# Layer-norm statistics of three layers moved from SBUF to a PSUM bank

## The diff under test

The statistics of layers 1 and 2, and of layer 3 for groups 0 to 5, are written by `bn_stats` to the first six columns of the slot's bank `ring[g]`, and read there. Those of layer 0, and of layer 3 for groups 6 and 7, stay in SBUF. The variance instruction signals by itself (`var_ready`), and `power` waits for it alone; `mean_scale` and `norm3` wait for the mean's own signal. Layer 0 has no mean instruction any more: its norm on GpSimd subtracts the mean as `bn_stats` wrote it. Stages 5 and 11, the next to write the bank, wait for the mean's signal (`nm_ready`) in place of the residual sum's (`y_ready`), but for stage 5 of the last group.

```diff
+        def stats(l, g, k):
+            if l == 0:
+                return stats0[g]
+            return late_stats3[g] if l == 3 and k >= GROUPS - 2 else ring[g][:, 0:6]
...
             def s5(g, kn, first=False):
...
                 if not first:
-                    pe.wait_ge(y_ready[3][g], kn)
+                    if kn == GROUPS - 1:
+                        pe.wait_ge(y_ready[3][g], kn)
+                    else:
+                        pe.wait_ge(nm_ready[3], count(g, kn - 1))
...
             def s11(g, k, last=False):
...
                 if not last:
-                    pe.wait_ge(y_ready[1][g], k + 2)
+                    pe.wait_ge(nm_ready[1], count(g, k + 1))
...
             def power(l, g, k):
                 n = 4 if l == 0 else 2
-                pool.wait_ge(nm_ready[l], count(g, k))
+                pool.wait_ge(var_ready[l], count(g, k))
...
             def mean_scale(l, g, k):
+                pool.wait_ge(nm_ready[l], count(g, k))
...
             def norm0(g, k):
...
-                    last = ts(nodes(X1[g])[:, t, :], nodes(X0[g])[:, t, :], nmean[0][g][:, t:t + 1], rstd[0][g][:, t:t + 1],
-                              ALU.add, ALU.mult)
+                    last = ts(nodes(X1[g])[:, t, :], nodes(X0[g])[:, t, :], stats0[g][:, 3 * t + 1:3 * t + 2],
+                              rstd[0][g][:, t:t + 1], ALU.subtract, ALU.mult)
...
             def statistics(l, g, k, last=False):
                 dve.wait_ge(y_ready[l][g], k + 1)
-                nc.vector.bn_stats(stats[l][g][:, :], by_turns(x3(g, last) if l == 3 else X[l][g])).then_inc(st_ready[l], 1)
+                nc.vector.bn_stats(stats(l, g, k), by_turns(x3(g, last) if l == 3 else X[l][g])).then_inc(st_ready[l], 1)
...
-                ts(powin[l][g][:, 0:2], stats[l][g][:, 2:6:3], 1.0 / F, EPS, ALU.mult, ALU.add)
-                ts(nmean[l][g][:, :], stats[l][g][:, 1:6:3], -1.0, None, ALU.mult).then_inc(nm_ready[l], 1)
+                ts(powin[l][g][:, 0:2], stats(l, g, k)[:, 2:6:3], 1.0 / F, EPS, ALU.mult, ALU.add).then_inc(var_ready[l], 1)
+                if l == 0:
+                    return
+                ts(nmean[l][g][:, :], stats(l, g, k)[:, 1:6:3], -1.0, None, ALU.mult).then_inc(nm_ready[l], 1)
```

More of the change, by code:

```diff
@@ L98, in build @@
         bv_sb = sb("bv_sb", [P, 2])
-        stats = [narrow(f"stats{l}_", 6) for l in range(4)]
-        nmean = [narrow(f"nmean{l}_", 2) for l in range(4)]
+        stats0, late_stats3 = narrow("stats0_", 6), narrow("late_stats3_", 6)
+        nmean = {l: narrow(f"nmean{l}_", 2) for l in (1, 2, 3)}
         powin = [narrow(f"powin{l}_", 4) for l in range(4)]
@@ L128, in build @@
         st_ready = [sem(f"st{l}_ready") for l in range(4)]
-        nm_ready = [sem(f"nm{l}_ready") for l in range(4)]
+        var_ready = [sem(f"var{l}_ready") for l in range(4)]
+        nm_ready = {l: sem(f"nm{l}_ready") for l in (1, 2, 3)}
         rstd_ready = [sem(f"rstd{l}_ready") for l in range(4)]
@@ L949, in first_power @@
             def first_power(g):
-                pool.wait_ge(nm_ready[0], g + 1)
+                pool.wait_ge(var_ready[0], g + 1)
                 tt(rstd[0][g][:, 0:2], powin[0][g][:, 0:2], minus_half[:, 0:2], ALU.pow).then_inc(rstd_ready[0], 1)
@@ L1309, in norm3 @@
             def norm3(g, k):
+                dve.wait_ge(nm_ready[3], count(g, k))
                 dve.wait_ge(rstd_ready[3], count(g, k))
```

## What the kernel has to compute

```python
def _layernorm(x, axis=-1, eps=1e-05):
    m = jnp.mean(x, axis=axis, keepdims=True)
    v = jnp.var(x, axis=axis, keepdims=True)
    return (x - m) / jnp.sqrt(v + eps)
...
    x = _layernorm(x + _L0_gnn_ref(...))   # (adj @ (x W + b)) / degree
    x = _layernorm(x + _L1_gnn_ref(...))   # relu(adj @ x @ W) * mask
    x = _layernorm(x + _L2_gnn_ref(...))   # relu(D (adj + I) D @ x @ W + bias)
    x = _layernorm(x + _L3_gnn_ref(...))   # attention transition, three hops, relu
```

## Baseline

| | before |
|---|---|
| median of 3 runs | 549.9 us |
| the profiled execution's own time | 550.79 us |
| its span in the profile | 549.0 us |
| TensorE matmul busy | 530.6 us (97%), granted clock 0.996 |
| VectorE busy | 491.6 us (90%), 1191 instructions |
| ScalarE busy | 418.2 us (76%) |
| GpSimd busy | 456.1 us (83%), 574 instructions |
| longest wait in total | GpSimd's power for VectorE's mean, 50.8 us in 53 waits |

### One profiled run, no edit

One profiled execution on the slowest core, in us unless ns is written; L12 is line 12 of the kernel. 1 busy time (PEld: TensorE's weight loads), 2 busy tenths in 40 slices (PEclk: granted clock), 3 DMA queues, 4 the chain that ended last, 5 costly groups with the idle time before them and its releaser, 6 DMA issues.

```text
span 549.0 us, 11692 instructions
## 1 busy us (share of the span) xinstructions
PE 530.6 (97%) x4064; PEld 505.8 (92%) x4064; DVE 491.6 (90%) x1191; ACT 418.2 (76%) x927; POOL 456.1 (83%) x574
## 2 busy tenths in 40 slices
PE   7899999999999999999999999999998999999993
PEld 7799999999999999999999999999998999999883
DVE  5998989989799898999899998998979988899877
ACT  6578797678968789596977879767896677965675
POOL 4898999979997899988999799997999878871264
PEclk9999999999999999999999999999999999999998
DMA  9823013240223301342032501324013210100004
GB/s 319 266 78 135 1 39 116 93 139 2 59 97 136 96 20 40 98 161 70 19 104 91 173 2 39 115 78 155 1 49 108 96 59 1 59 21 2 0 1 153
DMA packets 25258, 45.19 MB, mean 82 GB/s; under 512 B 3184, under 2 KB 3824, under 8 KB 25200
## 3 DMA queue, kind: packets, MB, share of 16 engines
q1 hardware_dynamic: 25056, 44.19, 24.5%
q10 hardware_dynamic: 144, 0.26, 0.1%
HBM read 36.05 MB, written 8.39 MB: 81 GB/s over the span
## 4 chain that ended last, share of the span: by engine, by line
PE 64%; DVE 26%; issue 4%; ACT 3%; POOL 3%; DMA 1%; POOLq 0%; DVEq 0%
PE pair L293 33%; PE ring L283 9%; PE ring L284 8%; PE ring L285 8%; DVE stats_ L1223 4%; DVE nod_lo L1263 3%; DVE P L1293 3%; DVE ring L1301 3%; PE ring L362 3%; DVE X L1307 2%; DVE alpha_lo L1241 2%; DVE nmean_ L1231 1%; DVE X L1254 1%; DVE powin_ L1230 1%; POOL xT_lo L981 1%
## 5 line engine op out<-in xcount | busy, mean ns | idle before, releaser
L947 POOL TENSOR_TENSOR rstd_<-powin_,minus_half 128x2 f32<-128x2 f32 (+1 forms) x124 | 104.2, 842 | 51.5 <-DVE nmean_ L1231 50.8
L668 ACT ACTIVATE X<-X,nmr_,rstd_ 128x256 f32<-128x256 f32 x190 | 102.6, 594 | 36.1 <-POOL nmr_ L964 35.9
L1223 DVE BATCH_NORM_STATS2 stats_<-X 128x6 f32<-128x512 f32 x128 | 89.7, 705 | 0.8
L585 ACT ACTIVATE fea_hi<-ring 128x512 fp32r<-128x512 f32 x96 | 55.9, 597 | 40.3 <-PE ring L285 33.1
L283 PE MATMUL ring<-adj_hi,nod_lo 128*128 128x256 f32 x256 | 74.1, 289 | 3.2 <-DVE nod_lo L1258 1.5
L283 PE MATMUL ring<-W_hi,fea_lo 128*128 128x256 f32 x256 | 71.9, 281 | 0.7 <-DVE fea_lo L1215 0.7
L1215 DVE TENSOR_TENSOR fea_lo<-ring,fea_hi 128x512 fp32r<-128x512 f32 x96 | 63.7, 681 | 9.8 <-ACT fea_hi L585 9.5
L284 PE MATMUL ring<-adj_lo,nod_hi 128*128 128x256 f32 x256 | 71.4, 279 | 0.0
L285 PE MATMUL ring<-adj_hi,nod_hi 128*128 128x256 f32 x256 | 71.4, 279 | 0.0
L285 PE MATMUL ring<-W_hi,fea_hi 128*128 128x256 f32 x256 | 71.2, 278 | 0.0
L284 PE MATMUL ring<-W_lo,fea_hi 128*128 128x256 f32 x256 | 71.2, 278 | 0.0
(11 more groups left out here) (123 smaller groups left out, 1902.7 us busy)
## 6 DMA issues: line engine op xcount, KB each, us to landing
adj_in<-adjT_dram SPq DMA_DIRECT2D x64, 256.0 KB, 3.3
xT_in<-xT_dram SPq DMA_DIRECT2D x32, 256.0 KB, 3.7
X<-x_dram SPq DMA_DIRECT2D x32, 256.0 KB, 2.7
out_dram<-X SPq DMA_DIRECT2D x32, 256.0 KB, 2.0
P<-wk_dram SPq DMA_DIRECT2D x3, 256.0 KB, 4.1
P<-w_dram SPq DMA_DIRECT2D x2, 256.0 KB, 4.8
X<-bk_dram SPq DMA_DIRECT2D x3, 128.0 KB, 4.3
P<-w_dram ACTq DMA_DIRECT2D x1, 256.0 KB, 3.7
```

The source lines that it names most:

```text
L585: return nc.scalar.activation(dst, src, ACT.Copy)
L668: half = nc.scalar.activation(nodes(target)[:, t, :], nodes(source)[:, t, :], ACT.Identity, scale=rstd[l][g][:, t:t + 1], bias=nmr[l][g][: ...
L947: tt(rstd[l][g][:, 0:n], powin[l][g][:, 0:n], minus_half[:, 0:n], ALU.pow).then_inc(rstd_ready[l], 1)
L1223: nc.vector.bn_stats(stats[l][g][:, :], by_turns(x3(g, last) if l == 3 else X[l][g])).then_inc(st_ready[l], 1)
```

## Forecast, written ahead of the run

The prediction took TensorE to bound the middle of the kernel, with VectorE nearly as full. From 549.9 us it took 2.4 us for six rounds and 1 us for the last groups, and added 0.5 us: 547.0 us, between 543.0 and 551.0 us.

## Measured

Slower: a run takes 6.1% more time than it did.

| | before | after |
|---|---|---|
| median | 550.86 us (6 runs, 549.21 to 553.1) | 584.74 us (6 runs, 584.03 to 586.11) |
| span in the profile | 549.0 us | 582.3 us |
| TensorE busy, granted clock | 530.6 us, 0.996 | 545.2 us, 0.992 |
| VectorE busy | 491.6 us, 1191 instructions | 481.8 us, 1159 instructions |
| GpSimd busy | 456.1 us | 493.3 us |

The ratio is 1.0606, with a 95% interval of 1.0576 to 1.0637: slower by 34 us. VectorE did 10 us less, as the change meant, but GpSimd did 37 us more, though it has 574 instructions in both profiles.

A forecast was written before the change was run, and what follows sets the result against it.

The forecast's parts named there:

- What changes on GpSimd: Layer 0: only that its 32 mean instructions on VectorE go, away from the backlog; no term for GpSimd's norm.
- What bounds the kernel: Middle of the kernel, 242 to 307 us: TensorE bounds it, busy 64.75 of 65.00 us; VectorE nearly as full, 59.35 us.
- Reads from PSUM escape the long waits: VectorE's narrow statistics reads: 240 ns on average from SBUF, 154 ns from PSUM; long ones of 0.80 and 1.18 us vanish.
- The backlog ends 1.7 us earlier: VectorE's work on stages 10 and 11, before layer 3's residual sum, ends 1.7 us earlier through two shortened narrow reads.
- The new gate comes 0.6 us earlier than the old: Fourth stage 5 of each round: waiting for the mean instead of the residual sum lets it start 0.6 us earlier.
- the 0.4 us that the sum took: TensorE at the fourth stage 5: takes back 0.4 us in each of six rounds, 2.4 us in all.
- the 0.5 us that the sum charged for stage 11: Last two groups: 0.5 us lost where stage 11 of the fourth graph waits for a late variance.
- The sum without the subtraction: Whole kernel: 549.9 - 2.4 - 1 + 0.5 = 547.0 us, with no term for the changed operation on GpSimd.
- the 1 us for the last two groups: Last two groups, where TensorE is more idle: 1 us gained from shorter VectorE chains.
- The strongest way to the other side: GpSimd delays PSUM reads equally; gate costs 1.1 us in each of six rounds, 556.5 us; slower by over 1%: 0.13.

## Review

### Why the prediction was wrong

The main cause: the change rewrote the norm of layer 0 on GpSimd from add to subtract, to save a negation on VectorE, and GpSimd's tensor_scalar with subtract and mult takes 1227 ns (median, 128x256, float32) where add and mult takes 560 ns. Put alone into the kernel before, that one line takes it from 548.6 to 584.5 us; the whole change takes 547.8 us with add in that line, and 547.8 us with that norm put back as it was.

- **What changes on GpSimd: missed, and this is the step that failed.** The prediction listed VectorE's instructions and the gates, and of layer 0 it said only that 32 mean instructions go, away from the backlog. The line that made them unneeded changed the ALU operation of 64 instructions on another engine, and the sum gave that no term. The runs give it 64 x 0.672 = 43 us of GpSimd time, of which 34 us came out as time of the kernel.
- **What bounds the kernel: right for TensorE, but only half of it.** TensorE was full (64.75 of 65.00 us). That says that nothing else delayed it at that load, and not how much room the others had. GpSimd was busy 83% of the whole span, but 58.74 of 65.00 us (90%) in that round. Most of its idle time there was spent waiting for VectorE's statistics (4.3 us in the round from 307 to 372.5 us), and these waits stayed when the round grew (4.9 us in 71 us). Between them stands a run of norms, attention products and low parts nearly without a gap. A round, from one residual sum of layer 3 of the fourth graph to the next, took 65.3 us before (306.10 to 371.42 us) and 69.8 us after (326.66 to 396.43). With the norm of layer 0 put back it took 65.2 us. GpSimd got 4 x 2 x 0.672 = 5.4 us more a round, and the round grew by 4.5 us. A plain extra norm instruction for each graph, 18 us in all and with add, made the kernel 11.5 us slower, which shows that GpSimd's time counts there without any subtraction.
- **Reads from PSUM escape the long waits: right.** In the changed kernel with the norm of layer 0 put back, the 88 variances and 88 means read from PSUM took 154 and 149 ns on average and 171 ns at most, while the 32 variances of layer 0, still read from SBUF, took 258 ns on average. In the kernel before single variances and means read from SBUF took up to 1060 and 1337 ns. The prediction's "while GpSimd is busy" fits the trace: in the round of the 65.00 us the two long reads (0.79 and 1.18 us) ran beside a subtraction of two tensors on GpSimd, and the longer ended within 0.03 us of it. No run took GpSimd's work away there, so that this is the cause is not shown. The Trainium skill, VectorE: DVE Perf Modes, section "Why PSUM operands drop a tier", says that the double-rate mode which reads one tensor through two ports needs both SBUF read ports, and that PSUM has one read port for VectorE. That may be the reason for the difference between 171 and 1337 ns; no run here shows which mode the narrow reads ran in.
- **The backlog ends 1.7 us earlier: mis-sized, about 1.2 us.** Measured from the start of the last matmul of the third product of stage 5 (306.44 us before, 305.99 us with the norm put back), the residual sum of the fourth graph ended 0.34 us later before (306.78) and 0.86 us earlier then (305.13). The two narrow reads of this round got shorter by (0.79 - 0.15) + (1.18 - 0.15) = 1.7 us as forecast (from the reads of the next round), but the low part of stage 5's first graph, which comes soon after the first of them, took 1.24 us in place of the 0.86 us that it took in the same round before. So 0.4 us of the saving went into a wide instruction with SBUF operands that follows.
- **The new gate comes 0.6 us earlier than the old: right in direction, 0.1 us in size.** The mean's end stands 0.23 us after the start of the matmul named above, where the old gate stood 0.34 us after. TensorE's distance there shrank from 0.49 to 0.38 us, 0.1 us a round in place of the 0.4 us that the sum took. In the whole kernel TensorE's recorded waits for that sum had been 1.0 us in five places, and with the norm put back it waited for a mean once, 0.3 us. That once is for both new gates, so the 0.5 us that the sum charged for stage 11 did not show.
- **The sum without the subtraction: too large a gain.** The gates and the statistics in PSUM came to 547.8 against 549.0 us, ratio 0.9993 (0.997 to 1.0015), and without layer 0's mean instruction, with add, to 0.998 (0.9962 to 0.9997). The forecast gain of 2.9 us is a ratio of 0.9947, outside both. Whether the 1 us for the last two groups was right cannot be told from these times.
- **The strongest way to the other side** was named as GpSimd holding up reads from PSUM, with the gate then costing 1.1 us a round. That did not happen: the reads took 171 ns at most. The kernel ended on the other side, at 584.7 us, by a way that the prediction did not list.

### What to carry to other kernels

Go through a diff by engine, and price each instruction whose operation, operand or shape changes, also where it looks like algebra that costs nothing: (x + (-m)) r and (x - m) r are not the same price on GpSimd. An engine that is busy 83% of the span may still have no room in the stretch that gets the extra work (GpSimd was busy 90% of a round in the middle); look at where in the round its idle time lies, and what ends it. When VectorE's narrow instructions are freed of their waits, count on part of the gain going to a wide instruction that reads SBUF behind them: here 0.4 of 1.7 us.

### What the runs showed of the hardware

- GpSimd's tensor_scalar on 128x256 float32 with two per-partition scalars: add, mult 554 to 560 ns (median in the four kernels without subtraction), subtract, mult 1224 and 1227 ns in the two with it. The difference of 0.67 us over 256 elements of a row is 2.6 ns an element. Swapping the one word on unchanged operands gives 1227 and 556 ns.
- The Trainium skill, GPSIMD Engine Reference, section "4.1 Engine selection", says of elementwise add, mul or max with one tensor input on GpSimd that it is roughly line-rate. With add, mult the trace has 560 / 256 = 2.2 ns for each element of a row, with subtract, mult 1227 / 256 = 4.8 ns, so one figure for both is wrong here. GpSimd's subtraction of two tensors takes 1196 / 512 = 2.3 ns an element in the same kernel, so it is not subtraction as such that is slow. Why tensor_scalar with subtract takes longer was not tried.
- Narrow 128x2 reads on VectorE took at most 171 ns from PSUM in the kernel with the norm put back; the kernel before had single ones from SBUF of up to 1337 ns.
- After TensorE had stood idle for 3.41 us from 21 us on in the changed kernel, its granted clock was 0.50 (1.2 GHz) from 24 to 28 us and 0.72 from 28 to 32 us; in the kernel before, with a wait of 1.54 us there, it stayed at 1.00.
